# High parts of h by casting transfers, more dots and low parts by TensorE, in a graph attention kernel

**Trace summary.** The page is one execution under the profiler, slowest core; times in us unless marked ns, Lnnn a source line. Parts: engine busy times, 40 slices in busy tenths (PEclk is TensorE's granted clock), DMA queues, the critical chain, the costliest instruction groups (busy, mean ns, idle before and its releaser), DMA issues.

```text
span 225.0 us, 4482 instructions; the slowest of 8 cores (222.5 to 225.0 us)
## 1 busy us (share of the span) xinstructions
PE 204.6 (91%) x1717; PEld 119.4 (53%) x1717; DVE 170.2 (76%) x307; ACT 141.2 (63%) x207; POOL 34.3 (15%) x60
## 2 busy tenths in 40 slices
PE   0579977899899897999999999999999999999993
PEld 0369953354555453555555555555655555555551
DVE  0787899899999969999994589999639696552005
ACT  3397869489999948497975477799416275441000
POOL 2477500530000009000000510000006000000000
PEclk9999999999999999999999999999999999999999
DMA  5987999999940008989900297200006941000005
GB/s 124 271 325 141 165 164 161 161 194 169 149 86 4 0 3 114 164 151 174 219 26 3 36 166 173 93 3 0 0 3 93 172 138 69 3 0 3 0 0 186
DMA packets 12905, 23.09 MB, mean 103 GB/s; under 512 B 979, under 2 KB 6611, under 8 KB 12884
## 3 DMA queue, kind: packets, MB, share of 16 engines
q0 software_dynamic: 8112, 14.16, 41.0%
q1 hardware_dynamic: 4624, 8.65, 12.0%
q10 hardware_dynamic: 148, 0.01, 0.0%
HBM read 21.24 MB, written 4.19 MB: 113 GB/s over the span
## 4 chain that ended last, share of the span: by engine, by line
PE 61%; DVE 2%; ACT 2%; issue 1%; DVEq 0%
PE acc L822 18%; PE acc L823 18%; PE acc L821 18%; PE acc_rest L834 2%; PE acc_rest L838 2%; PE acc_rest L836 2%; ACT prob L428 1%; DVE h_lo L529 1%; DVEq L80 0%; PE turn_ps L792 0%; DVE score L635 0%; ACT h_hi L374 0%; DVE gated L617 0%; PE turn_ps L798 0%; DVE x_sb L665 0%
## 5 line engine op out<-in xcount | busy, mean ns | idle before, releaser
L821 PE MATMUL acc<-h_hi,prob_hi 128*128 128x460 f16 x256 | 91.3, 357 | 0.9 <-DVE prob_lo L642 0.9
L823 PE MATMUL acc<-h_hi,prob_lo 128*128 128x460 f16 x256 | 91.4, 357 | 0.0
L822 PE MATMUL acc<-h_lo,prob_hi 128*128 128x460 f16 x256 | 91.4, 357 | 0.0
L428 ACT ACTIVATE prob<-score,dots 128x512 f32<-128x512 f32 x64 | 43.2, 713 | 20.3 <-DVE score L635 20.3
L649 DVE SCALAR_TENSOR_TENSOR prob_lo<-prob,prob_hi 128x1024 f16<-128x1024 f32 x30 | 36.6, 1220 | 11.5 <-ACT prob_hi L443 11.5
L443 ACT ACTIVATE prob_hi<-prob 128x1024 f16<-128x1024 f32 x30 | 31.7, 1057 | 16.8 <-PE acc L823 14.7
L823 PEld LDWEIGHTS acc<-h_hi,prob_lo 128*128 128x128 f16 x256 | 24.8, 97 | 25.0
L821 PEld LDWEIGHTS acc<-h_hi,prob_hi 128*128 128x128 f16 x256 | 24.7, 97 | 20.0 <-DVE prob_lo L642 1.4
L822 PEld LDWEIGHTS acc<-h_lo,prob_hi 128*128 128x128 f16 x256 | 24.8, 97 | 18.6
L316 POOL DMA_DIRECT2D mask<-gate_row x11 | 14.4, 1797 | 128.2 <-ACT gate_row L417 128.2
L635 DVE SCALAR_TENSOR_TENSOR score<-s_row,d_steep,mask 128x512 f32<-128x512 f32 x44 | 31.0, 746 | 0.0
(11 more groups left out here) (72 smaller groups left out, 196.3 us busy)
## 6 DMA issues: line engine op xcount, KB each, us to landing
mask<-in_adj POOLq DMA_DIRECT2D x16, 512.0 KB, 15.7
mask<-gate_row POOLq DMA_DIRECT2D x11, 512.0 KB, 8.4
x_sb<-in_x SPq DMA_DIRECT2D x8, 512.0 KB, 10.3
out<-x_sb SPq DMA_DIRECT2D x16, 256.0 KB, 3.0
w_src_b<-in_w_src SPq DMA_DIRECT2D x1, 256.0 KB, 10.7
score<-in_w_dst ACTq DMA_DIRECT2D x1, 2.0 KB
score<-in_b ACTq DMA_DIRECT2D x1, 0.0 KB
w_sb<-in_w ACTq DMA_DIRECT2D x1, 4.0 KB, 6.9
```

What stands on the lines that cost most here:

```text
L428: nc.scalar.activation(prob[:, q % 2, half, :], score[:, q % 2, half, :], ACT.Exp, bias=dots[:, j, 0:1]).then_inc(prob_ready, 1)
L821: nc.tensor.matmul(out_main, p_hi, hi[:, 0:MAIN], start=start, stop=False)
L822: nc.tensor.matmul(out_main, p_hi, lo[:, 0:MAIN], start=False, stop=False)
L823: last = nc.tensor.matmul(out_main, p_lo, hi[:, 0:MAIN], start=False, stop=stop)
```

**Timings so far.**

| what | value |
|---|---|
| median of 3 runs | 227.04 us (227.02 to 227.19) |
| the profiled execution's own time | 226.78 us |
| its span on the slowest core (core 6) | 225.0 us |
| spans of the 8 cores | 222.5 to 225.0 us |
| TensorE matmul busy | 204.6 us (91%) |
| VectorE busy | 170.2 us (76%) |
| ScalarE busy | 141.2 us (63%) |
| 0 to 27 us: TensorE, VectorE, ScalarE busy | 17.7, 17.1, 17.2 us |
| 27 to 45 us: TensorE, VectorE, ScalarE busy | 14.5, 16.6, 12.1 us |
| 45 to 75 us: TensorE, VectorE, ScalarE busy | 28.5, 29.3, 28.6 us |
| 75 to 100 us: TensorE, VectorE, ScalarE busy | 22.9, 22.6, 17.1 us |
| first product of unit 0 starts at | 45.26 us |

**Computes.**

```python
# per core: x is 2048 x 512 float32, adj is 2048 x 2048 int32
h = jnp.maximum(_layernorm(x, axis=-1), 0.0)
s_src = jnp.einsum('bnh,h->bn', h, attn_w_src)
s_dst = jnp.einsum('bnh,h->bn', h, attn_w_dst)
scores = leaky_relu(s_src[:, :, None] + s_dst[:, None, :] + attn_b[0], negative_slope=0.2)
scores = jnp.where(adj + eye(N) == 0, -jnp.inf, scores)
attn = jax.nn.softmax(scores, axis=-1)
out = x + jnp.einsum('bij,bjh->bih', attn, h)
```

**Modification.** The dots of tiles 0 to 7 are by TensorE (before: 0, 1, 2, 3, 5, 7 and 9), those of tiles 8 to 15 by VectorE. ScalarE copies only h_hi of pairs 0 to 2 (tiles 0 to 5); that of pairs 3 to 7 is written by five transfers of GpSimd's queue, float32 to float16 from SBUF to SBUF, issued after block 0's adjacency and before block 1's. The low parts of tiles 0 to 5 are by TensorE and ScalarE (before: 0 to 3), with the first sum of them ahead of spread_s(0), and VectorE does pairs 3 to 7, pair 3 in the prelude in the place of pair 2, and the others at other pairs of units. Two of VectorE's dots for block 1 fall away, and block 1's gate is spread at unit 12.

```diff
-    TURNED = [0, 1, 2, 3, 5, 7, 9]
+    TURNED = [0, 1, 2, 3, 4, 5, 6, 7]
-    PE_LO = [0, 1, 2, 3]
-    DVE_LO = [2, 3, 4, 5, 6, 7]
+    PE_LO = [0, 1, 2, 3, 4, 5]
+    DVE_LO = [3, 4, 5, 6, 7]
...
-    SUM_S_AT = {1: (0, 3), 2: (K, K + 1, K + 2), 3: (2 * K, 2 * K + 1, 2 * K + 2, 2 * K + 2)}
-    H_HI_ORDER = [0, 1, 2, 3, 4, 5, 6, 7]
-    H_LO_AT = {1: 3, 2: 4, 4: 5, 5: 6, 6: 7}
-    H_HI_AT = {0: 4, 2: 5, 3: 6, 4: 7}
+    SUM_S_AT = {1: (), 2: (K, K + 1, K + 1, K + 2), 3: (2 * K, 2 * K + 1, 2 * K + 2, 2 * K + 2)}
+    H_HI_ORDER = [0, 1, 2]
+    H_HI_CAST = [3, 4, 5, 6, 7]
+    H_LO_AT = {1: 4, 2: 5, 3: 6, 5: 7}
...
-    SPREAD_GATE_AT = {1: 13, 2: 12, 3: 12}
+    SPREAD_GATE_AT = {1: 12, 2: 12, 3: 12}
...
+            def cast_h(k):
+                tiles = slice(2 * k, 2 * (k + 1))
+                pool.wait_ge(h_full_ready, 2 * (k + 1))
+                pool.dma_start(h_hi[:, tiles, 0:H], h_full[:, tiles, :]).then_inc(h_hi_cast[k], 16)
...
             load_adj(0, 3)
+            for k in H_HI_CAST:
+                cast_h(k)
...
-                if t in (3, 5, 7, 9, 11, 13, 15):
-                    take_turned((3, 5, 7, 9, 11, 13, 15).index(t))
-                if t in (5, 7, 9, 11, 13, 15):
-                    take_dots((5, 7, 9, 11, 13, 15).index(t))
+                if t % 2 == 1:
+                    take_turned(t // 2)
+                if t % 2 == 1 and t > 1:
+                    take_dots(t // 2 - 1)
...
             take_s_row(0)
+            low_part_of_h(0)
             open_pair(0, 4)
             open_pair(0, 5)
-            low_part_of_h(0)
+            low_part_of_h(1)
             open_pair(0, 6)
-            low_part_of_h(1)
             high_part_of_h(2)
             low_part_of_h(2)
+            low_part_of_h(3)
             take_gate_row(0)
             for u in range(SINGLES):
                 exponentials(u)
                 high_half(u)
-            low_part_of_h(3)
-            high_part_of_h(3)
+                if u in (1, 2):
+                    low_part_of_h(u + 3)
...
-                if q in H_HI_AT:
-                    high_part_of_h(H_HI_AT[q])
...
-                dve.wait_ge(h_hi_ready, H_HI_ORDER.index(k) + 1)
+                dve.wait_ge(h_hi_cast[k], 16)
...
-            sum_dot(4, 0)
-            sum_dot(6, 0)
+            sum_dot(8, 0)
+            sum_dot(9, 0)
             make_masks(0, 0)
-            sum_dot(8, 0)
             open_pair(0, 0)
+            open_pair(0, 1)
+            search(0, 1)
             sum_dot(10, 0)
             sum_dot(11, 0)
-            open_pair(0, 1)
-            search(0, 1)
...
-            low_part_of_h(2)
+            low_part_of_h(3)
...
+            sum_h_lo(0)
             spread_s(0)
-            for m in range(3):
+            for m in range(1, 4):
                 sum_h_lo(m)
...
             spread_gate(0)
-            sum_h_lo(3)
-            keep_clock(10)
+            sum_h_lo(4)
+            sum_h_lo(5)
+            keep_clock(4)
```

More of the change, by code:

```diff
@@ L167, in gnn_layer @@
         h_hi_ready = sem("h_hi_ready")
+        h_hi_cast = {k: sem(f"h_hi_cast{k}") for k in H_HI_CAST}
         h_lo_by_dve = sem("h_lo_by_dve")
```

**After the run.** Change in run time: -0.5%.

The changed kernel takes 226.07 us (median of 7 runs, 225.56 to 226.62); the kernel before, run beside it, 227.12 us (median of 7). The ratio is 0.995 with a 95% interval of 0.9934 to 0.9966: faster by half a per cent. One run of the kernel before in that comparison (231.78 us) was disturbed and is left out of the ratio.

A forecast was written before the change was run, and what follows sets the result against it. The prediction took TensorE to set the end from unit 0 on and a serial chain before it. Its terms summed as 227.0 + 1.3 - 3.2 = 225.1 us; it predicted 225.2 us, range 223.6 to 228.3.

The forecast's parts named there:

- TensorE sets the end from unit 0 on, a serial chain before it: Whole kernel: time is the start of unit 0 (45.3 us) plus block 0's waits, about 3.3 us, plus fixed products.
- The waits in block 0 go nearly whole, a gain of 3.0 to 3.3 us: Block 0, TensorE: waits for h_lo (2.0 us) go, those for prob_lo and s_row (0.8 and 0.5 us) nearly whole.
- Unit 0 starts about 1.3 us later: Prelude chain: first low-part sum ahead of spread_s and a low part ahead of ScalarE's opens start unit 0 1.3 us later.
- VectorE's saved dot of no use: Prelude: VectorE loses one dot, which cannot help unit 0 start sooner, since VectorE then waits for the opens.
- The two costs that the prediction names: Prelude: s_row about 1 us later, and one more low part of 0.58 us on ScalarE ahead of its opens.
- TensorE's idle time there, put at 1.1 us: Prelude: TensorE waited 1.1 us ahead of spread_s; the 2.0 us low-part sum cannot use all of it.
- The casts fit in the queue: Transfer queue: five casts, 8 us in all, delay block 1's adjacency and later gate transfers, but the slack just holds.
- The slack that the prediction put up for this: Gate transfers of units 8 to 15: landing about 50 us before, needed by VectorE at 59 us, slack about 9 us.
- The estimate of 1.6 us for each cast: Full transfer queue: each 256 KB cast, half of a gate transfer, estimated by bytes at 1.6 us, 8 us in all.
- The sum: Whole kernel: 227.0 us, plus 1.3 us for unit 0's later start, minus 3.2 us of waits, gives 225.1 us.

**Why the prediction was right in direction and inside its range, and where its terms were off.**

**The main cause of the measured outcome.** The kernel gains 3.65 us behind its first unit of products (from its start to the last sums 173.5 us before and 169.85 us after, on every core, all of it in the first block of 16 units) and gives 2.6 us of it back in the mean over the cores ahead of that unit, between the last dots and its first product, because the sum of a low part was put ahead of spread_s (the small products from which s_row is made) on TensorE, and two low parts ahead of and between the opens on ScalarE. With only that order put back, the changed kernel took 223.66 us, 3.3 us under the kernel before, and the stretch between the last dots and the first unit fell from 17.1 to 14.6 us in the mean, where the change as made took 226.07 us, about 1 us under the kernel before.

**TensorE sets the end from unit 0 on, a serial chain before it: held.** In every kernel that was run the stretch from unit 0 to the last sums was the same to 0.05 us on all 8 cores, whenever unit 0 started.

**The waits in block 0 go nearly whole, a gain of 3.0 to 3.3 us: held, a little under-sized.** Measured 3.65 us, all in block 0 (47.30 us before, 43.65 us after, while a later block took 43.08 us in both): TensorE's waits of 2.0 us for h_lo, 0.8 us for prob_lo and 0.5 us for s_row shrank to 0.2 us in all, which is 3.1 us, and about 0.5 us more does not show in the listed waits. Two of its parts were shown by experiment. Moving the last low parts of h ahead of the scores that wait for block 1's gate, and that gate one unit forward, in the kernel before and alone, gave 1.8 us of the stretch and 225.15 us in all, more than the whole change. Four of the copies given to casting transfers are worth 1.0 us in the changed kernel (with ScalarE making them again it took 227.28 us, as much as the kernel before), and nothing in the kernel before with the low parts and the gate moved. The remaining 0.8 us is a difference of these numbers. VectorE's lighter list is the likely cause, but this was not run by itself, and the parts need not add up.

**Unit 0 starts about 1.3 us later: the step that was mis-sized.** The mechanism was named rightly (a sum of 2 us ahead of spread_s, a low part ahead of the opens, VectorE's saved dot of no use since it then waits for the opens), and VectorE did wait 2.33 us there. The size was too small twice. The two costs that the prediction names, 1 us for s_row and 0.58 us for the low part, add up to 1.6 us and not to 1.3 us (TensorE's idle time there, put at 1.1 us, is 1.28 us in the trace); against the core that it read, s_row came 1.36 us later (3.68 us behind the last dots against 2.32 us), the opens started another 0.5 us later, and unit 0 came 1.7 us later. And it read the slowest core's rows alone. On five of the eight cores s_row came 1.0 us behind the last dots, since there VectorE, held by a late adjacency tile for at most 0.5 us and not for 1.8 to 2.3 us, had s_lo ready in time. From the last dots to unit 0 the kernel before took 14.0 to 14.2 us on these five and 15.2 to 15.4 us on three; the changed one 17.0 to 17.1 us on all. So the loss is 1.7 us against the core that the prediction read and about 3 us on most, 2.6 us in the mean.

**Not in the prediction: the eighth tile of dots on TensorE.** With it ScalarE has one more copy of 0.57 us and a dots row of 0.17 us in the loop that ends with the last dots. On two cores the dots came 12 us after the shift of tiles 8 to 11, where the kernel before needed 10.7 to 10.9 us on all. In their timelines ScalarE starts the normalisation of those tiles up to 0.7 us after their shift is ready, behind its own earlier rows. That reading of the cause is argued from the timeline, and this part of the change was not run by itself. The other kernels point the same way: wherever TensorE has the eighth tile of dots, the slowest core needs 12.0 to 12.5 us, with five casts or one and in either order of the prelude; with the dots of before no core needs more than 11.2 us, with four casts or none. It costs 0.4 us in the mean here.

**The casts fit in the queue: held in its outcome.** Behind unit 0 no wait for a transfer shows. The slack that the prediction put up for this was not needed on the core profiled: the casts had landed by 41.6 us, before the first gate transfer was issued at 45.43 us, and gate transfers took 8.8 us to land instead of 8.4 us. The estimate of 1.6 us for each cast was not measured by itself. Nor do the casts hold the stretch from the dots to unit 0: with four of the five given back to ScalarE it stayed at 17.1 us.

**The sum.** Predicted +1.3 - 3.2 = -1.9 us. Measured in the means over the cores: +0.4 + 2.6 - 3.65 = -0.65 us by the profiles, and -1.05 us in the timed medians. The gain was under-sized by 0.45 us, the loss between the dots and unit 0 by 1.3 us, and the 0.4 us of the dots were left out. That the time of 226.07 us still came within 1 us of the 225.2 us predicted is in part luck: one error offset some of the others, and the range was 4.7 us wide, more than four times the measured change.

**What to carry to other kernels.**

Ahead of the first product the order in each engine's list can matter more than the work in it: here the work added there cost nothing measurable from the dots to unit 0 once the order was right (14.6 us against 14.5 us before), and 2.6 us with a helper product of 2 us ahead of the one that feeds the serial chain. When a critical engine waits at the end of a stage, look first for an item that stands behind an unrelated wait in the feeding engine's list; moving it adds no work, and here gave half of what was gained behind unit 0, and a shorter time than the whole change. Read a stretch on every core before sizing a term, since a late input on the slowest core can hide slack that the other cores do not have; and expect relief of one engine to pay only where its result is the one that ends last: the same four casts gave 1.0 us in one kernel and nothing in the other.

**What the runs showed of the hardware that was not expected.**

A pair of float32 products of 128x512 took 2.04 us at 31.90 us and 1.10 us at 39.41 us in the changed kernel, though the profile gives the granted clock as 1.00, the 2.4 GHz level, in both windows. The eight float16 products of 128 columns from 34.16 us on started 0.107 us apart (34.16, 34.27, 34.38), and the filler products of 512 columns from 46.53 us on took 1.03 us for four, 0.22 us from one to the next. The Trainium skill, page "TensorE: Matmul & The Clock Gate", section "Wait — 56ns, not 53.3ns?", gives 106.7 ns between such products of 128 columns at 1.2 GHz and 215.7 ns for 512 columns at 2.4 GHz; the starts agree with the first in the slow stretch and with the second in the fast one. The granted clock of the profile and the spacing of the products thus disagree in the slow stretch, from 31.90 us to 36.83 us at least, where a float16 product of 512 columns took 0.63 us against 0.38 us at 38.37 us. What slowed the products is not shown beyond that, and the durations are what the chain of the prelude felt: priced at the fast duration of 1.10 us, the sum ahead of spread_s would have looked half as dear.

A casting transfer of 256 KB from SBUF to SBUF in the shared queue landed 8.9 to 12.3 us after its issue (core 5). Adjacency loads took longer to land in kernels with casts: as the mean over the cores of the median load, 16.8 and 18.1 us with five casts (the change, and the change with the order put back), 17.1 us with four, 15.7 us with one, and 15.7 and 16.2 us with none. The medians of single cores spread by 2.6 to 3.6 us in the kernel before and the change, so a comparison of one core with another says little here.
